# A decoder layer with routed experts: the order of the tokens by expert is made group by group and kept in DRAM

**Profiler page.** One profiled execution on the slowest core, in us unless ns is written; L12 is line 12 of the kernel. 1 busy time (PEld: TensorE's weight loads), 2 busy tenths in 40 slices (PEclk: granted clock), 3 DMA queues, 4 the chain that ended last, 5 costly groups with the idle time before them and its releaser, 6 DMA issues. The chain is left out here.

```text
span 1620.1 us, 23456 instructions
## 1 busy us (share of the span) xinstructions
PE 1315.6 (81%) x6718; PEld 874.9 (54%) x6718; DVE 1191.5 (74%) x1695; ACT 923.6 (57%) x2151; POOL 1090.8 (67%) x932
## 2 busy tenths in 40 slices
PE   2266696998799789969978997997797566999996
PEld 1143474566467456646745664574564435555554
DVE  0199999999999999999999999999961142222331
ACT  3566569857956885796588569647624400222221
POOL 1699989898888989888797988877631001434342
PEclk9667799999999999999999998998998575999999
DMA  5111210211112121112202110221109000222221
GB/s 155 40 40 40 78 43 31 79 64 34 48 54 73 34 73 53 47 37 69 71 28 80 40 59 21 73 67 33 53 28 323 1 30 13 42 43 42 44 46 26
DMA packets 66347, 91.42 MB, mean 56 GB/s; under 512 B 10256, under 2 KB 37904, under 8 KB 66224
## 3 DMA queue, kind: packets, MB, share of 16 engines
q1 hardware_dynamic: 58736, 79.70, 15.4%
q0 software_dynamic: 7488, 10.23, 3.8%
HBM read 75.75 MB, written 14.16 MB: 55 GB/s over the span
## 5 line engine op out<-in xcount | busy, mean ns | idle before, releaser
L918 POOL TENSOR_TENSOR shared<-shared 128x512 f32<-128x512 f32 x512 | 641.6, 1276 | 60.4 <-DVE shared L820 54.0
L820 DVE TENSOR_TENSOR_SCAN shared<-bank,shared 128x512 f32<-128x512 f32 x512 | 621.1, 1213 | 19.2 <-ACT bank L704 15.2
L704 ACT ACTIVATE bank<-shared,a_neg 128x508 f32<-128x508 f32 x512 | 359.7, 706 | 157.3 <-DVE shared L820 157.0
L566 PE MATMUL bank<-ident,shared 128*128 128x128 f32 x2048 | 326.9, 293 | 101.9 <-DVE acc L827 88.2
L566 PEld LDWEIGHTS bank<-ident,shared 128*128 128x128 f32 x2048 | 257.0, 151 | 238.7 <-DVE shared L820 135.3
L827 DVE SCALAR_TENSOR_TENSOR acc<-bank,c_tok,acc 128x512 f32<-128x512 f32 x480 | 350.1, 729 | 15.5 <-PE bank L566 14.1
L1122 POOL DMA_INDIRECT out<-e_y,slot x39 | 61.9, 1587 | 139.5 <-DVE e_y L1235 136.6
L892 POOL TENSOR_TENSOR shared<-shared 128x508 f32<-128x508 f32 (+2 forms) x96 | 109.6, 1142 | 18.0 <-ACT shared L677 14.2
L625 ACT ACTIVATE sc<-bank,s_nmax 128x128 f32<-128x128 f32 x256 | 92.6, 390 | 36.8 <-DVE s_nmax L772 36.8
L1197 ACT ACTIVATE e_xT<-e_bank 128x256 f32<-128x256 f32 x39 | 15.0, 384 | 164.5 <-PE e_bank L1136 164.5
L1225 DVE SCALAR_TENSOR_TENSOR e_act<-e_th,e_bank 128x512 f32<-128x512 f32 x39 | 26.8, 688 | 106.5 <-ACT e_th L1208 106.5
(11 more groups left out here) (175 smaller groups left out, 2330.9 us busy)
## 6 DMA issues: line engine op xcount, KB each, us to landing
shared<-b_rows SPq DMA_DIRECT2D x128, 256.0 KB, 3.2
ctx_at<-in_ctxT SPq DMA_DIRECT2D x8, 1024.0 KB, 6.8
shared<-in_x SPq DMA_DIRECT2D x8, 512.0 KB, 3.8
x<-in_x SPq DMA_DIRECT2D x8, 512.0 KB, 4.0
xs<-xn SPq DMA_DIRECT2D x8, 512.0 KB, 3.2
out<-x SPq DMA_DIRECT2D x8, 512.0 KB, 3.0
shared<-in_rt_gate SPq DMA_DIRECT2D x1, 4096.0 KB, 16.3
shared<-in_rt_up SPq DMA_DIRECT2D x1, 4096.0 KB, 26.4
```

The lines of the kernel that those rows point to most:

```text
L566: ins = nc.tensor.transpose(m.hT[i % HT_BANKS][:, c * P:(c + 1) * P], m.h[:, n % H_RING, c, b * P:(b + 1) * P], m.ident[:])
L704: nc.scalar.activation(m.dA[i % DA_RING].rearrange("p (b t) -> p b t", b=GB)[:, :, 1:P], m.dt[g % 2][:, c, :].rearrange("p (b t) -> p b t" ...
L820: nc.vector.tensor_tensor_scan(m.h[:, n % H_RING, c, :], m.dA[i % DA_RING], m.u[:, i % U_RING, :], 0.0, ALU.mult, ALU.add).then_inc(S["h_r ...
L918: tt(m.u[:, i % U_RING, :], m.dtx[g % 2][:, c, :], m.bb[:, n % B_RING, :], ALU.mult).then_inc(S["u_ready"], 1)
```

**Timings so far.**

| what | us |
|---|---|
| median of 3 runs | 1623.7 |
| the profiled execution, its own time | 1621.81 |
| span of its trace | 1620.1 |
| TensorE matmuls busy | 1315.6 (81%) |
| VectorE busy | 1191.5 (74%) |
| ScalarE busy | 923.6 (57%) |
| GpSimd busy | 1090.8 (67%) |
| last store of the output's base issued | 1320.32 from the start |

**Reference program.**

```python
x = x + attn(layernorm(x))                    # state-space scan, 512 channels x 16 states
x = x + xattn(ctx, layernorm(x), mask, ...)   # 8 heads, ends with "... + b_out"
h = layernorm(x).reshape(-1, 256)             # 4096 tokens
logits = h @ gate_w                           # 4096 x 8
top_val, top_id = max(logits), argmax(logits)
xs = h * sigmoid(top_val)
act = silu(einsum('th,ehi->eti', xs, rt_gate)) * einsum('th,ehi->eti', xs, rt_up)
y = einsum('eti,eih->eth', act, rt_down)
routed = einsum('eth,te->th', y, onehot(top_id))
shared = silu(h @ sh_gate) * (h @ sh_up) @ sh_down
x = x + shared + routed
```

**Change tried.** Each group now ranks its own tokens: TensorE (step `rk`) multiplies a triangular matrix and ones with the one-hot rows and adds the start of each expert's region and the running counts `base`; VectorE picks each token's place and keeps the new counts; GpSimd (steps `sc`) scatters the token numbers to the list `order` in DRAM with four indirect DMAs. The one-hot rows are no longer stored. The list holds a region of 4224 places for each expert and is filled with the number of a spare row at the start. The routing stage computes from the counts only which expert and which rows of the list each of the 39 tiles has. The token numbers of a tile are looked up with an indirect DMA of their own (`find`), five tiles ahead. In the expert loop GpSimd waits for the landing of scatter j-1 at the head of an iteration, then issues the lookup of tile j+5, the gather of tile j+3 and scatter j. The bias `b_xo`, which GpSimd added to `x1`, is added on TensorE by one more matmul of one row. The slot tables are written anew, most steps by zero to a few slots, and GpSimd's `sc` steps stand in slots 116 to 137.

```diff
+CAP = TOKENS + P
+SPARE = E - 1
...
-             ("mb", 0): 69, ("xs", 0): 75}
+             ("xs", 0): 81, ("sc.0", 0): 116, ("sc.1", 0): 124, ("sc.2", 0): 131, ("sc", 0): 137}
...
+    none = a["order"].rearrange("(t r) c -> t (r c)", r=P)
+    assert none.shape[0] <= 3 * P
+    return loads + [(a[name][TOKENS:TOKENS + P, :], m.x1[:, 0, :]) for name in ("xs", "out")] + [
+        (none[t:min(t + P, none.shape[0]), :], m.none[0:min(P, none.shape[0] - t), :]) for t in range(0, none.shape[0], P)]
...
-                elif name == "oh":
-                    sp.wait_ge(S["onehot"], g + 1)
-                    sp.dma_start(a["onehot"][bass.ts(g, P), :], m.small["oh"][:]).then_inc(S["oh_stored"], 16)
...
             sp.wait_ge(S[name], 16 * GROUPS)
+            sp.wait_ge(S["scattered"], 16 * GB * GROUPS)
...
-                        ins = mm(o, m.q_up[:, kk, b * P:(b + 1) * P], m.w_xo[:, KD + kk, :], False, kk == KD - 1)
+                        mm(o, m.q_up[:, kk, b * P:(b + 1) * P], m.w_xo[:, KD + kk, :], False, False)
+                    ins = mm(o, m.plus_one[32:33, :].broadcast_to([1, P]), m.b_xo, False, True)
...
+                elif name == "rk":
+                    pe.wait_ge(S["onehot"], g + 1)
+                    wait_read(pe, "rk", 0, g - 1)
+                    row = m.plus_one[0:1, :].broadcast_to([1, P])
+                    blocks = out[:, 0:(GB + 1) * E].rearrange("p (b e) -> p b e", e=E)
+                    mm(blocks, row, m.region[0:1, :, :], True, False)
+                    mm(blocks, m.before[:], m.oh[:, GB:2 * GB + 1, :], False, False)
+                    for b in range(1, GB + 1):
+                        mm(blocks, m.plus_one.broadcast_to([P, P]), m.oh[:, GB - b:2 * GB + 1 - b, :], False, False)
+                    ins = mm(blocks, row, m.base[0:1, :].unsqueeze(1).broadcast_to([1, GB + 1, E]), False, True)
...
+                elif name == "rk":
+                    wait_full(dve, "rk", 0, g)
+                    wait_count(dve, "scattered", 16 * GB * g)
+                    blocks = bank("rk", 0, g)[:, 0:(GB + 1) * E].rearrange("p (b e) -> p b e", e=E)
+                    at = m.small["eq"][:].rearrange("p (b e) -> p b e", e=E)
+                    nc.vector.tensor_tensor(at, blocks[:, 0:GB, :], m.oh[:, GB:2 * GB, :], ALU.mult
+                                            ).then_inc(S["place"], 1)
+                    nc.vector.tensor_copy(m.base[:], blocks[:, GB, :]).then_inc(bank_free("rk", 0, g), 1)
+                    dve.wait_ge(S["place"], 2 * g + 1)
+                    nc.vector.tensor_reduce(m.small["place"][:], at, AX.X, ALU.add).then_inc(S["place"], 1)
+                    dve.wait_ge(S["place"], 2 * g + 2)
+                    nc.vector.tensor_copy(m.place[:], m.small["place"][:]).then_inc(S["place_ready"], 1)
...
-                elif name == "bx":
-                    pool.wait_ge(S["ln2_ready"], GB * (g + 1))
-                    tt(m.x1[:], m.x1[:], m.b_xo[:].unsqueeze(1).broadcast_to([P, GB, D]), ALU.add).then_inc(S["bias_added"], 1)
...
+                elif name == "sc":
+                    if part == 0:
+                        wait_count(pool, "scattered", 16 * GB * g)
+                        nc.gpsimd.iota(m.token[:], [[P, GB]], base=g * GT, channel_multiplier=1).then_inc(S["tokens"], 1)
+                        pool.wait_ge(S["tokens"], g + 1)
+                        pool.wait_ge(S["place_ready"], g + 1)
+                    nc.gpsimd.indirect_dma_start(a["order"], bass.IndirectOffsetOnAxis(ap=m.place[:, part:part + 1], axis=0),
+                                                 m.token[:, part:part + 1], None).then_inc(S["scattered"], 16)
...
-        s_oh, s_const, s_iota, s_ones, s_counts, s_seq, s_spread, s_slots, s_first = (
-            sem("t_" + n) for n in ("onehot", "const", "iota", "ones", "counts", "chain", "spread", "slots", "first"))
-
-        def gather(table, column, place, signal):
-
-            nc.gpsimd.indirect_dma_start(x[:, place, :], None, a["xs"],
-                                         bass.IndirectOffsetOnAxis(ap=table[:, column:column + 1], axis=0)
+        s_const, s_iota, s_ones, s_seq, s_rows, s_first = (
+            sem("t_" + n) for n in ("const", "iota", "ones", "chain", "rows", "first"))
+        s_token = [sem(f"t_token{i}") for i in range(T_RING)]
+
+        def find(j):
+
+            nc.gpsimd.indirect_dma_start(token[:, j:j + 1], None, a["order"],
+                                         bass.IndirectOffsetOnAxis(ap=row[:, j:j + 1], axis=0)
+                                         ).then_inc(s_token[j % T_RING], 16)
+
+        def gather(pool, j, signal):
+
+            pool.wait_ge(s_token[j % T_RING], 16 * (j // T_RING + 1))
+            nc.gpsimd.indirect_dma_start(x[:, j % X_RING, :], None, a["xs"],
+                                         bass.IndirectOffsetOnAxis(ap=token[:, j:j + 1], axis=0)
                                          ).then_inc(signal, 16)
 
         with nc.Block() as block:
-            @block.sync
-            def _(sp):
-                sp.dma_start(oh[:].rearrange("p (g b) e -> p g (b e)", g=GROUPS),
-                             a["onehot"].rearrange("(g p) c -> p g c", p=P)).then_inc(s_oh, 16)
-
             @block.gpsimd
             def _(pool):
                 gp = nc.gpsimd
-                gp.memset(ident[:], 0.0).then_inc(s_iota, 1)
-                gp.memset(before[:], 1.0).then_inc(s_iota, 1)
-                gp.iota(row_i[:], [[1, P]], base=0, channel_multiplier=0).then_inc(s_iota, 1)
-                gp.iota(token_i[:], [[P, SEQS + 1]], base=0, channel_multiplier=1).then_inc(s_iota, 1)
-                pool.wait_ge(s_iota, 4)
+                gp.iota(lane_i[:], [[0, 1]], base=0, channel_multiplier=1).then_inc(s_iota, 1)
+                gp.iota(count_i[:], [[1, TILES]], base=0, channel_multiplier=0).then_inc(s_iota, 1)
+                gp.memset(ident[:], 0.0).then_inc(s_const, 1)
+                pool.wait_ge(s_const, 1)
                 gp.affine_select(out=ident[:], in_=ident[:], compare_op=ALU.not_equal, fill=1.0, base=0,
                                  pattern=[[-1, P]], channel_multiplier=1).then_inc(s_const, 1)
-
-                gp.affine_select(out=before[:], in_=before[:], compare_op=ALU.is_gt, fill=0.0, base=0,
-                                 pattern=[[1, P]], channel_multiplier=-1).then_inc(s_const, 1)
-                pool.wait_ge(s_slots, 2)
+                pool.wait_ge(s_const, 2)
+                pool.wait_ge(s_rows, 1)
+                for j in range(T_RING):
+                    find(j)
                 for j in range(X_RING):
-                    gather(slot, j, j, s_first)
+                    gather(pool, j, s_first)
                 pool.wait_ge(s_first, 16 * X_RING)
-
-            @block.tensor
-            def _(pe):
-                pe.wait_ge(s_oh, 16)
-                pe.wait_ge(s_const, 2)
-                pe.wait_ge(s_ones, 1)
-                flat = oh[:].rearrange("p s e -> p (s e)")
-                nc.tensor.matmul(psum[0][:, 0:SEQS * E], before[:], flat, start=True, stop=True)
-                nc.tensor.matmul(psum[1][:, 0:SEQS * E], ones[:], flat, start=True, stop=True).then_inc(s_counts, 1)
-                pe.wait_ge(s_spread, 3)
-                for t in range(SEQS):
-                    ins = nc.tensor.matmul(psum[2][:, 0:2 * TILES], at_lane[:, t, :],
-                                           at_tile[:, t, :, :].rearrange("p a j -> p (a j)"),
-                                           start=(t == 0), stop=(t == SEQS - 1))
-                ins.then_inc(s_slots, 1)
 
             @block.vector
             def _(dve):
 
                 v = nc.vector
                 v.memset(ones[:], 1.0).then_inc(s_ones, 1)
-                dve.wait_ge(s_iota, 4)
-                link(v.tensor_copy(row[:], row_i[:]))
-                link(v.tensor_copy(token[:], token_i[:]))
-                link(v.tensor_scalar(steps[:], row[:, 0:SEQS], float(P), None, ALU.mult))
+                dve.wait_ge(s_iota, 2)
+                link(v.tensor_copy(lane[:], lane_i[:]))
+                link(v.tensor_copy(count[:], count_i[:]))
+                link(v.tensor_scalar(steps[:], count[:, 0:SEQS], float(P), None, ALU.mult))
                 dve.wait_ge(s_ones, 1)
-                dve.wait_ge(s_counts, 1)
-                in_tile = psum[0][:, 0:SEQS * E].rearrange("p (s e) -> p s e", e=E)
-                counts = psum[1][:, 0:SEQS * E].rearrange("p (s e) -> p s e", e=E)
-                for e in range(E):
-                    ins = v.tensor_tensor_scan(incl[:, :, e], ones[:, 0:SEQS], counts[:, :, e], 0.0, ALU.mult, ALU.add)
-                link(ins)
-                total = incl[:, SEQS - 1, :]
-
-                link(v.tensor_tensor(more[:], total.unsqueeze(2).broadcast_to([P, E, SEQS]),
+                link(v.tensor_tensor(more[:], base[:].unsqueeze(2).broadcast_to([P, E, SEQS]),
```

(151 more changed lines are left out.)

**Forecast.** The prediction took VectorE to pace the token groups and GpSimd's wait, lookup, gather and scatter to pace the expert loop: 1623.7 + 5 + 6 - 20.6 + 26.5 = 1640.6 us, predicted as 1640, range 1618 to 1662.

**Outcome.** The edit cost 5.9% of the run time.

The changed kernel takes 1718.45 us, the median of 4 runs (1714.15 to 1719.81). The kernel before takes 1623.1 us in the same comparison. The ratio is 1.0591, with a 95% interval of 1.0559 to 1.0623: 5.9% slower. The forecast was slower as well, but by about 17 us, and it was about 95.

The account below looks back on a forecast made before the run.

Parts of the forecast that it names:

- three of four terms: Whole kernel: the forecast's terms were groups +5 us, their end +6, routing stage -20.6 and loop over experts +26.5.
- the sequence on GpSimd: Loop over experts: GpSimd waits for scatter j-1 to land, then issues lookup, gather and scatter j, 7.06 us per tile.
- 26.5: Loop over experts: the forecast's added time in us, from 232.1 to 258.6 between its first and last scatter.
- The expert loop: Its 39 scatters: 33 tiles at 7.06 us, two steps of 5.77 and three of about 4.7, 258.6 us in all.
- the 6.11 us per tile before: Loop over experts, kernel before: the spacing of its scatters, claimed to be set by TensorE.
- the 4.48 read from the last two scatters: Loop over experts: claimed us from one scatter's start to the next where the next waited for it.
- TensorE should keep its clock: Loop over experts: claimed that TensorE's clock stays as before despite the new waits; no time was added for it.
- The groups of tokens: Eight groups: four small VectorE operations each, some 6 us; GpSimd's slack takes the scatters; counted 5 us with reordered slots.
- The end of the phase: Last group: ranking waits for the last down projection; scatters and their landing close about 6 us later than the plain store.
- Routing: Stage before the loop over experts: 18.3 us in place of 38.9 down to the first transpose, a gain of 20.6.

**Why the prediction was wrong: a chain through two engines counted as one engine's sequence.**

The direction was right, by a sum in which three of four terms were far too small. It was in part luck: the sequence on GpSimd that the forecast rested on costs the loop about 11 us by itself (below), and with this in place of 26.5 the same sum gives about 1625 us, no change.

**The expert loop, the main cause.** The prediction took the new order of waits as a sequence on GpSimd alone, one tile at a time: landing of the scatter, lookup, gather, next scatter, 7.06 us per tile, 258.6 us for the loop. Measured were 316.2, against 232.1 before. The step that failed was to check only whether GpSimd can keep the pace. TensorE runs its program in order and transposes the tokens of tile j+3 before the gate and up matmuls of tile j+2 and the down matmuls that end tile j+1. A gather that waits for scatter j-1 therefore holds back the result of tile j+1, and the circle from scatter to scatter closes after two tiles. In the trace of the changed kernel that circle holds, in us: result copied, scatter issued and landed, 0.43 + 0.27 + 1.60 + 2.56; lookup 1.28; gather 2.73; TensorE 8.16 with its starts. That is 17.03 for two tiles, 8.5 per tile, above GpSimd's 7.06. The Trainium skill (PSUM — Partial Sum Buffer, section "Engine vs sequencer instructions") says that matmuls start and complete in program order. The trace agrees: in the changed kernel the up and down matmuls at 1419.47 come only after the transposes at 1414.84, for which TensorE had idled 3.15 us.

The prediction also took the 6.11 us per tile before as TensorE's work. By the trace of that kernel TensorE alone needs 5.82. Most of the rest is the same circle without the landing, which already took 12.1 us for two tiles: result copied and scatter issued 0.43 + 0.27 + 1.59, a gap of 0.30, gather 2.8, then 0.87 until the gate matmuls start and 5.87 until the next result is there. So it had no slack for anything put into it, and the measured rhythms add up. With the landing in place of the gap (2.56 for 0.30) two tiles come to 14.4 us, and with only the wait moved most took 14.3. With the lookup alone (1.28) they come to 13.4, and with only the wait put back they took 13.5. With both and with gate matmuls slower by 1.4 they come to 17.0, and they took 17.05.

The 84.0 us were taken apart by runs:

| kernel | loop, us |
|---|---|
| before | 232.1 |
| before, with the wait moved to the head of the iteration | 279.4 |
| changed | 316.2 |
| changed, wait put back before the scatter | 252.6 |
| changed, wait put back and lookup behind the gather | 234.4 |
| changed, five token buffers in place of three | 238.0 |

Putting the wait back takes 63.5 us off the loop and the whole kernel from 1718.45 to 1655.37 us; moving the lookup behind the gather takes another 18.3 off the loop and brings the kernel to 1636.93. The last row separates the two readings of the same wait. With five buffers the gather runs far enough ahead that the circle through TensorE has time, only GpSimd's own sequence is left, and the loop takes 238.0 us. Counted out for the 33 steps with a lookup that the changed kernel has (33 of 6.66, two of 5.4, three of 4.1), this sequence gives an estimate of 243 us. So the sequence that the prediction computed costs about 11 us, and the chain that it missed costs the rest. Even that sequence was sized too long: from the start of a scatter to what waits for its landing it is 4.18 us, not the 4.48 read from the last two scatters, and a tile took 6.7 us, not 7.06.

**"TensorE should keep its clock".** It did not. Windows of the changed kernel, one pair of tiles (stretch, its us, busy us of TensorE, its weight loads, VectorE, ScalarE, GpSimd, granted clock, DMA share, GB/s):

```profile
1414.80:1419.00 4.20, 3.84 (x8) 1.68 (x9) 0.00 (x0) 0.38 (x1) 1.37 (x3) 0.59 0.26 31
1406.00:1414.80 8.80, 5.69 (x21) 3.18 (x20) 2.14 (x4) 1.47 (x3) 5.01 (x4) 1.00 0.21 30
1419.00:1423.00 4.00, 4.00 (x20) 2.79 (x19) 1.42 (x3) 1.09 (x2) 0.69 (x1) 1.00 0.16 33
```

The gate matmuls of that pair lie in the first stretch. The granted clock is full (2.4 GHz) ahead of the gap and from 1419 on. In the 4.2 us behind the 3.15 us of idleness it is 0.59 in the mean, so most of them ran at the lower level of 1.2 GHz. Four gate matmuls took 3.35 us there and 1.88 where TensorE had not idled. Over the run these matmuls cost 101.5 us instead of 77.6. So about 24 of the 84 us are the waits' price paid a second time. The Trainium skill (TensorE: Matmul & The Clock Gate, Part 1) has the same two levels, and by that page's rule an idle engine falls back to the lower; the trace agrees. In the kernel before with only the wait moved, TensorE idled 1.5 to 1.9 us ahead of the transposes, and pairs with slow gate matmuls took about 15.9 us and those without 14.3.

**The groups of tokens.** Forecast were 5 us more, for small VectorE operations, with the slack of GpSimd taking the rest. Measured were 15.0 from the start (17.3 from the first accumulation, which came 2.2 us earlier), and the cause is one that the prediction never priced: the bias add moved from GpSimd to a matmul on TensorE. With that matmul left out, the stretch from the first to the last accumulation of the scans took 1110.2 us against 1127.3, and 1109.5 before. So ranking, scatters, the new slots and the add that GpSimd no longer does together cost this stretch less than 1 us by one trace of each kernel, and the bias matmul 17. (GpSimd had no bias add in either of the two runs, with the matmul and without it.) The whole kernel fell by 24.3 us, from 1655.37 to 1631.07; the two traces differ by 21.0, of which 17.1 lie in that stretch and 4.6 between the scans and the routing stage. Both of these kernels have the wait of the loop put back before the scatter. The matmul has one row of weights, and each of its instructions took 426 ns, against 379 for those with 128 rows on as many columns. The Trainium skill (TensorE: Matmul & The Clock Gate, section "Why this matters for your kernels") says that a single matmul with K=32 takes as long as one with K=128. The trace agrees in that K=1 is no cheaper. TensorE was busy 529 of 600 us in the groups, and VectorE waited for it ahead of the sums onto `x`: 16.7 us in all with the matmul, 1.9 without.

**The end of the phase.** Forecast were 6 us, measured 4.6 up to the last base store and 13.6 behind it. The order of events was as forecast, the size was not: ranking, four scatters and their landing were given 6 us together, and the last scatter alone took 9.1 from issue to landing. The timeline of the changed kernel, and the landings of the first and of the last two scatters of token numbers:

```profile
1341.54 0.17 DVE L838 CAST place<-s_place 128x4 uint32<-128x4 f32 x1
1342.47 1.04 POOL L952 DMA_INDIRECT order<-token,place  x1 [7.53 <-DVE place L838]
...
1346.35 0.96 POOL L952 DMA_INDIRECT order<-token,place  x1 [0.30 <-issue]
```

```profile
DMA to landing us min/median/max: 5.0/5.0/5.0
```

```profile
DMA to landing us min/median/max: 7.9/8.5/9.1
```

Four scatters, 1.27 us apart, land 5.0 to 9.1 us after their issue, so 9.74 us pass between the last one's end on GpSimd and the routing stage at 1357.05. In the traces of the other kernels with these scatters this gap is 7.1 to 10.7 us.

**Routing.** Forecast were 18.3 us for the stage down to the first transpose, measured 18.6, against 38.9 before. This gain of 20 us is real, and the losses around it add up to 117.

**What to carry to other kernels.**

Before moving a wait, follow the result it holds back through every engine's program order until the circle closes, count the tiles that it spans, and divide. A wait that one engine can afford may stand in a circle of two tiles that already is as long as the work (here 12.1 us beside 11.6 of TensorE's), and then every microsecond on it counts in each round; more buffers or issuing the urgent transfer first takes it out again. A "free" matmul of one row costs a full one, here 17 us over the groups, where TensorE has little slack, so price an operation on the engine it goes to, not only on the one it leaves.

**What the runs showed of the hardware that was not expected.**

- Scatters of 128 single 4-byte numbers to DRAM, issued 1.27 us apart, landed later and later, the first after 5.0 us and the last after 9.1, about 2.65 us apart (1347.5 to 1355.4 for the four). Two stores of 512 KB were still moving when the first was issued, but they were done by 1344.1, ahead of all four landings. Lookups of the same size in the other direction, issued just as close, landed in 2.6 to 2.7 us each. The Trainium skill (DMA: Bandwidth & Descriptors, "Specifications") says that a transfer below 512 B becomes a read-modify-write; whether this is the reason was not tried.
- An accumulating scatter of 128 rows of 1 KB frees what waits for it 4.1 to 4.2 us after its start on GpSimd, of which 1.6 are the engine's own. Where the wait stood right in front of the next scatter, the last two scatters of the loop started 4.4 to 4.8 us apart (4 traces); why this is longer was not tried.
- A gap of 3.15 us in TensorE's work was followed by gate matmuls at 3.35 us in place of 1.88, and nearly the same again in each pair of tiles (3.3 to 3.4 us).
